# Masking of attention probabilities in the last four steps: two pairs on TensorE, four on GpSimd, 26 on VectorE

## The edit

In steps 32 to 35 TensorE hides two pairs of 32 (before: eight), VectorE 26 (before: 24) and GpSimd four (before: none): pairs 0, 8, 16 and 24 of a step. GpSimd does it with two instructions, a minimum with a large number and a product with an array `keep` (one minus the mask, of the four blocks concerned, written by ScalarE in step 32 by four more instructions). VectorE's masked write becomes one scalar_tensor_tensor, (mask < 0.5) min probability, in steps 16 to 19 as well. The number of buffers goes from six to eight and the lag of the value products from two blocks to three, in steps 32 to 35 alone.

```diff
     def lag(self, u):
-        return 2 if self.tail(u) else 1
+        return 3 if u >= NTB else 2 if self.tail(u) else 1
+
+    def buffers(self, u):
+        return 8 if u >= NTB else 6 if self.tail(u) else 4
 
     def by_vector(self, u, j, p):
-        return self.tail(u) and (2 * j + p) % 4 in ((1, 2, 3) if u >= NTB else (1, 3))
+        return self.tail(u) and (2 * j + p) % 4 in (1, 3) or u >= NTB and (2 * j + p) % 16 not in (0, 4, 8)
+
+    def by_pool(self, u, j, p):
+        return u >= NTB and (2 * j + p) % 8 == 0
...
+        keep = work[:, 0:S // 4].bitcast(FP8).rearrange("p (j q) -> p j q", q=GW)
...
-                    hidden = maskT[g % 2][:, j, c0:GW].bitcast(mybir.dt.uint8).unsqueeze(1).to_broadcast([P, 2, GW - c0])
-                    dve.copy_predicated(prob_at(u, j, p)[:, :, c0:GW], hidden,
-                                        nothing[:, 0:1].unsqueeze(2).to_broadcast([P, 2, GW - c0])).then_inc(cleared, 1)
+                    hidden = maskT[g % 2][:, j, c0:GW].unsqueeze(1).to_broadcast([P, 2, GW - c0])
+                    part = prob_at(u, j, p)[:, :, c0:GW]
+                    dve.scalar_tensor_tensor(part, hidden, 0.5, part, ALU.is_lt, ALU.min).then_inc(cleared, 1)
...
+                def wipe_hidden(u, j, p):
+
+                    g, _ = st.attend(u)
+                    c0 = max(0, j - GT * (g % NG)) * P
+                    part = prob_at(u, j, p)[:, :, c0:GW]
+                    if u == NTB:
+                        pool.wait_ge(kept, j // 4 + 1)
+                    pool.wait_ge(taken["exp"], st.slot[("exp", u, j, p)][1])
+                    link(pool.tensor_scalar(part, part, 3.0e38, None, ALU.min))
+                    pool.tensor_tensor(part, part, keep[:, j // 4, c0:GW].unsqueeze(1).to_broadcast([P, 2, GW - c0]), ALU.mult).then_inc(wiped, 1)
...
+                    part = prob_at(u, j, p)[:, :, c0:GW]
+                    if u == NTB and st.by_pool(u, j, p):
+                        act.activation(keep[:, j // 4, c0:GW], maskT[g % 2][:, j, c0:GW], ACT.Identity, bias=one[:, 0:1], scale=-1.0,
+                                       saturate=False).then_inc(kept, 1)
+                    act.activation(part, ring[slot][:, :, c0:GW], ACT.Exp, scale=float(DK) ** -0.5).then_inc(taken["exp"], 1)
...
-                        later = st.by_vector(u, j, p)
+                        later = st.by_vector(u, j, p) or st.by_pool(u, j, p)
...
+                    if st.by_pool(u, j, 0):
+                        pe.wait_ge(wiped, wiped_upto[u, j, 0])
```

More of the change, by code:

```diff
@@ L629, in attention @@
         weighted = sem("weighted")
-        cleared = sem("cleared")
+        cleared, wiped, kept = sem("cleared"), sem("wiped"), sem("kept")
         counted, ranged, pool_chain = sem("counted"), sem("ranged"), sem("pool_chain")
@@ L675, in attention @@
             chunks.append(chunks[-1] + (st.blocks(a[0]) if a else 0))
-        cleared_upto, place, freed, clears, recent = {}, {}, {}, 0, {}
+        cleared_upto, wiped_upto, place, freed, clears, wipes, recent = {}, {}, {}, {}, 0, 0, {}
         for u in range(GT, st.n):
@@ L681, in attention @@
                     cleared_upto[u, j] = clears
-                    k = min(range(6 if st.tail(u) else 4), key=lambda k: recent.get(k, -1))
+                    wipes += st.by_pool(u, j, p)
+                    wiped_upto[u, j, p] = wipes
+                    k = min(range(st.buffers(u)), key=lambda k: recent.get(k, -1))
                     place[u, j, p], freed[u, j, p] = k, recent.get(k, -1) // 2 + 1
@@ L688, in prob_at @@
             k = place[u, j, p]
-            return prob[:, k] if k < 4 else sc[:, k - 4, PW:].rearrange("p (a q) -> p a q", q=GW)
+            return prob[:, k] if k < 4 else sc[:, k % 2, (PW if k < 6 else 0):(S if k < 6 else PW)].rearrange("p (a q) -> p a q", q=GW)
         dots_upto = {}
@@ L1045, in _ @@
                             foresee(u + 1, e[1] - 3)
+                for u in range(NTB, st.n):
+                    for e in st.plan[u]:
+                        if e[0] == "a" and st.by_pool(u, *e[1:]):
+                            wipe_hidden(u, *e[1:])
             @block.scalar
@@ L1055, in exps @@
                         act.wait_ge(pv_done, freed[u, j, p])
-                    act.activation(prob_at(u, j, p)[:, :, c0:GW], ring[slot][:, :, c0:GW], ACT.Exp, scale=float(DK) ** -0.5).then_inc(taken["exp"], 1)
+                    part = prob_at(u, j, p)[:, :, c0:GW]
[3 more added lines that the diff above has]
+                    act.activation(part, ring[slot][:, :, c0:GW], ACT.Exp, scale=float(DK) ** -0.5).then_inc(taken["exp"], 1)
                 def quad_out(u):
```

## What the kernel has to compute

```python
masked_scores = jnp.where(causal[None], -jnp.inf, idx_scores)
_, top_idx = jax.lax.top_k(masked_scores, K)                       # K = 128
allow = zeros((b, s, s), bool).at[..., top_idx].set(True)
scores = jnp.einsum('bthd,bshd->bhts', q, k) / jnp.sqrt(DK)
scores = jnp.where(allow[:, None], scores, -jnp.inf)
attn = jax.nn.softmax(scores, axis=-1)
out = jnp.einsum('bhts,bshd->bthd', attn, v)
x = x + out @ w_o.T                                                # then x + ffn(layernorm(x))
```

## Where the time went without the edit

| | us |
|---|---|
| Time, median of three (lowest to highest) | 2179.55 (2171.78 to 2181.31) |
| The profiled execution's own time / its span | 2182.98 / 2181.2 |
| Busy in the span: PE / DVE / ACT / POOL | 1747.0 / 1580.2 / 1450.3 / 715.9 |
| Busy from 1800 to 1850: PE / DVE / ACT / POOL | 47.67 / 40.66 / 43.03 / 0.00 |
| Busy from 1850 to 1900: PE / DVE / ACT / POOL | 48.32 / 41.00 / 41.53 / 0.00 |
| Copy of pO (line 1062) that ends step 32 / step 35, start in the span | 1831.59 / 1935.5 |

### Profiler output for the unedited kernel

The page is one execution under the profiler, slowest core; times in us unless marked ns, Lnnn a source line. Parts: engine busy times, 40 slices in busy tenths (PEclk is TensorE's granted clock), DMA queues, the critical chain, the costliest instruction groups (busy, mean ns, idle before and its releaser), DMA issues. The chain is left out here.

```text
span 2181.2 us, 28671 instructions
## 1 busy us (share of the span) xinstructions
PE 1747.0 (80%) x8844; PEld 650.4 (30%) x8844; DVE 1580.2 (72%) x3340; ACT 1450.3 (66%) x2605; POOL 715.9 (33%) x1098
## 2 busy tenths in 40 slices
PE   7994457777787888886897778888888889968996
PEld 4552112232223222332223223222322232223332
DVE  6662568878897888955776886788688878755555
ACT  3441888978775768466887887776577738854441
POOL 5663334433553451032443443355344000000000
PEclk9997558889998999998998879899899999988997
DMA  3538421000000000013324000000000000011002
GB/s 116 175 119 158 76 28 35 13 21 20 11 10 21 18 13 20 8 28 49 40 39 104 19 13 25 20 14 1 31 1 1 1 2 20 1 60 39 0 0 78
DMA packets 81739, 78.91 MB, mean 36 GB/s; under 512 B 10368, under 2 KB 77568, under 8 KB 81456
## 3 DMA queue, kind: packets, MB, share of 16 engines
q1 hardware_dynamic: 81584, 77.05, 14.9%
HBM read 47.87 MB, written 28.57 MB: 35 GB/s over the span
## 5 line engine op out<-in xcount | busy, mean ns | idle before, releaser
L855 DVE CUSTOM_DVE_ANT_0 work<-ring,work 128x1024 bf16<-128x1024 f32 (+7 forms) x768 | 670.2, 910 | 148.8 <-PE ring L1274 133.2
L1056 ACT ACTIVATE prob<-ring 128x1024 f32<-128x1024 f32 (+3 forms) x552 | 475.5, 883 | 281.3 <-PE ring L1200 277.0
L1198 PE MATMUL ring<-Q,K 99*128 99x512 bf16 (+3 forms) x1280 | 429.0, 366 | 77.5 <-ACT prob L1056 24.6
L1274 PE MATMUL ring<-K,Q 96*128 96x512 bf16 (+3 forms) x1264 | 363.9, 378 | 122.1 <-DVE mx L855 54.3
L1017 POOL TENSOR_TENSOR sc<-sc,relu 128x512 f32<-128x512 f32 (+3 forms) x234 | 270.7, 1157 | 326.5 <-DVE relu L844 191.0
L1200 PE MATMUL ring<-maskT,hide 128*128 128x512 fp8e4 x960 | 341.3, 364 | 0.0
L1142 ACT ACTIVATE unread<-sc,small 128x256 fp8e4<-128x256 f32 (+14 forms) x240 | 301.2, 1255 | 13.5 <-POOL small L981 6.1
L1217 PE MATMUL pO<-prob,V 128*32 128x512 f32 (+3 forms) x2208 | 269.0, 562 | 15.8 <-ACT prob L1056 13.4
L1187 PE MATMUL ring<-kiT,qi_t 64*128 64x512 f32 (+3 forms) x624 | 178.5, 652 | 62.0 <-DMA qi_t<-qi_scratch 34.9
L1274 PEld LDWEIGHTS ring<-K,Q 96*128 96x128 bf16 x1264 | 91.5, 100 | 457.6 <-DVE mx L855 192.5
L1198 PEld LDWEIGHTS ring<-Q,K 99*128 99x128 bf16 x1280 | 123.2, 101 | 338.8 <-ACT prob L1056 102.4
(11 more groups left out here) (187 smaller groups left out, 2355.4 us busy)
## 6 DMA issues: line engine op xcount, KB each, us to landing
qk_parts<-stage SPq DMA_DIRECT2D x16, 768.0 KB, 7.4
K<-qk_parts SPq DMA_DIRECT2D x48, 256.0 KB, 10.0
Q<-qk_parts SPq DMA_DIRECT2D x192, 64.0 KB, 2.4
xn<-x_dram SPq DMA_DIRECT2D x8, 512.0 KB, 6.9
qi_scratch<-qi SPq DMA_DIRECT2D x8, 512.0 KB, 3.1
xg<-x_dram SPq DMA_DIRECT2D x8, 512.0 KB, 4.1
x_scratch<-xg SPq DMA_DIRECT2D x8, 512.0 KB, 3.0
x<-x_scratch SPq DMA_DIRECT2D x8, 512.0 KB, 6.0
```

The lines of the kernel that those rows point to most:

```text
L855: dve.tensor_tensor_reduce(out=junk[:, c % 2, 0:w], in0=view(key, w), in1=bias[:, k * PW:k * PW + w], scale=1.0, scalar=-3.0e38, op0=ALU.a ...
L1056: act.activation(prob_at(u, j, p)[:, :, c0:GW], ring[slot][:, :, c0:GW], ACT.Exp, scale=float(DK) ** -0.5).then_inc(taken["exp"], 1)
L1198: mm = pe.matmul(r[:, a, c0:GW], keys(g, h, j * P, P), Q99[g % 2][:, h, c0:GW], start=True, stop=later)
L1274: mm = pe.matmul(r[:, c // 512, 0:cw], Q99[g % 2][0:KR, h, t * P:(t + 1) * P], (first_keys[:, h, :] if u == NT else keys(g, h, k * PW + c, ...
```

## Timing with the edit

Slower: a run takes 1.2% more time than it did.

The time went up: 2203.47 us (median of four, 2199.41 to 2204.55) against 2177.38 us (median of four), a ratio of 1.0118 with a 95% interval of 1.0091 to 1.0146. The profiled execution took 2203.26 us, its span 2201.5 us.

A forecast was written before the change was run, and what follows sets the result against it. No engine alone was taken to bound the last four steps, with ScalarE setting the pace. The terms, -7 + 2 + 2 + 1 - 2 = -4 us, taken as -5, gave 2174 us, between 2163 and 2187.

The forecast's parts named there:

- VectorE's loss beside a busy GpSimd: Last four steps: VectorE's masking takes longer beside a busy GpSimd, counted as 1 us; its 27 us a step hardly change.
- The way to a slower kernel that was named: Last four steps: GpSimd late, stalls of 1 us or more in 16 pairs, VectorE slowed, about 2192 us; slower: chance 0.16.
- The saving from fewer pairs masked on TensorE: Last four steps: six masked pairs of eight leave TensorE each step, so 7 us of ScalarE's 10 us of waits can go.
- value products that follow the scores by three blocks in place of two: End of each of the last four steps: one block more of value products idles ScalarE some 0.5 us, 2 us in all.
- keep, the array that ScalarE writes for GpSimd's product: Step 32: the four instructions that write keep cost ScalarE up to 2 us.
- the faster instruction in steps 16 to 19: Steps 16 to 19: 64 shorter instructions save 5 us of VectorE's time, perhaps 2 us of it on the path.

## Looking back

### Why the prediction was wrong

**The main cause.** The forecast was 2174 us, some 5 us less than before; the kernel took 2203.5 us in place of 2177.4 us. GpSimd's two instructions for a pair, a minimum and a product, read SBUF, and they held up VectorE's masks, which read two tensors from SBUF: a mask that started during the product took 3.02 us in place of 1.21 us, one beside the minimum up to 2.06 us. The four pairs that GpSimd took over cost VectorE 9.4 us a step (27.6 to 37.1 us busy), so that VectorE, which had had 7 us to spare in 34.6 us, set the pace: a step took 40.6 us, and the last four steps 24.4 us more. Without GpSimd's instructions, the four pairs left unmasked, the kernel took 2171.1 us and a step 32.3 us. With those pairs still unmasked, but GpSimd running the same instructions on data that nobody uses or waits for, it took 2203.3 us and 39 to 42 us a step; with GpSimd filling that unused buffer without reading, 2166.9 us and 32.3 us.

**The step that failed: VectorE's loss beside a busy GpSimd, taken as 1 us in all.** It was set by two means of VectorE's masked write in the kernel before, 1.36 us over all steps and 1.31 us in the last four, where GpSimd was idle; VectorE's 27 us a step were to hardly change. The loss measured 38.6 us of VectorE's time over the four steps (129.0 us for 80 full masks, of 1024 elements a partition, in place of 97.5, 14.8 us for the eight of 768 elements in place of 7.6). The means hid it twice: the first was mostly of the very steps without GpSimd, and within steps 16 to 19 only 18 of the 52 full masks started during one of GpSimd's large sums. Single instructions in the trace before had the price. In its timeline of step 17 (start, us):

```profile
1015.96 1.27 POOL L1017 TENSOR_TENSOR sc<-sc,relu 128x512 f32<-128x512 f32 x1 [1.45 <-DVE sc L844]
1016.07 2.33 DVE L864 COPY_PREDICATED sc<-maskT,small 128x1024 f32<-128x1024 uint8 x1
```

The mask took 2.33 us in place of 1.31 us and ended 1.17 us after the sum did: it lost 1.02 us to a sum of 1.27 us over as many elements as half a pair. So did others: the 16 of those masks that started with 0.18 us or more of a sum left all ended 1.16 to 1.20 us after that sum. GpSimd's product goes over a whole pair, so that a loss of some 2 us for each of the 16 pairs, 32 us of VectorE's time, was there to be estimated.

The Trainium skill states the rule: "SBUF — State Buffer", section "Who interferes with whom", says that a VectorE instruction with two inputs in SBUF contends with a GpSimd instruction that reads SBUF, not with one that only writes it, because its second input comes through the read interface that the two engines share. The runs agree: a mask took 3.02 us beside GpSimd's product and 1.22 us beside fills, which only write.

**The way to a slower kernel that was named had the wrong engine in front.** It was TensorE that would wait for GpSimd's late result, 1 us or more in each of the 16 pairs, for 2192 us; a slowed VectorE was named beside it, without a price of its own. TensorE did wait 12.0 us there, but taking that wait away while GpSimd went on working gave nothing back (2203.3 us): TensorE then waited 19.7 us for VectorE's masks (11.7 + 8.0 us). Being late was not the price of GpSimd's part; holding up VectorE was.

**The saving from fewer pairs masked on TensorE was there, with its terms mis-sized.** ScalarE was to wait 7 us less for scores; against this stood 2 us for value products that follow the scores by three blocks in place of two, and 2 us for keep, the array that ScalarE writes for GpSimd's product: 3 us to the good. With GpSimd's instructions alone left out, the last four steps took 143.4 us against 151.3 us, 7.9 us to the good. The saving was set too low: ScalarE's waits for scores, the first of each step apart, fell from 12.6 us to 3.4 us, and steps 33 to 35 each began 0.4 us earlier besides. The two costs were not set too high: ScalarE's waits at the ends of the steps rose from 4.7 us to 7.8 us, and the instructions for keep took ScalarE 3.1 us, the first of them in a time in which it waited anyway. This holds for four pairs that nobody masks; with TensorE masking them, and no keep, a step took 34.1 us against 34.6 us, so that most of the gain needs these pairs to cost nothing anywhere.

**For the faster instruction in steps 16 to 19, 2 us were counted; the runs do not show them.** VectorE's full masks there did become shorter (1.42 to 1.31 us in the mean on the buffers of prob, 1.60 to 1.48 us on those of sc), and its busy time fell by 5.6 us, but these four steps took 227.5 us before and 227.4 us after. In the four other kernels with this instruction they took 223.9 to 228.6 us, so that one execution of each cannot tell 2 us from nothing.

### What to carry to other kernels

An idle engine is not free if its instructions hold up those of the engine that it is to relieve: here the four pairs given to GpSimd cost VectorE 9.4 us a step, as much as nearly eight masks of 1.22 us of its own. Before work is moved between VectorE and GpSimd, look in the trace for single instructions of the one that overlap one of the other, and compare their longest with their shortest; a mean over overlapping and separate ones does not show the price. When a wait for a new helper appears in the profile, let the helper run on data that nobody uses: that tells its lateness from what it does to its neighbours.

### What the runs showed of the hardware

- The hold-up looks like taking turns rather than sharing: a full mask that started during GpSimd's product ended about 1.1 us after it, and each of the 16 products, which all started some 0.4 us before the end of a mask, took 2.25 to 2.27 us. One product that started with no mask under way, in the kernel with GpSimd on other data, took 2.00 us (the last line below), so that a product seems to wait for the mask under way.
- GpSimd's minimum, with one input, holds VectorE up less than its recorded length: masks beside it took at most 2.06 us, although it took 2.77 to 3.54 us, and one that started 0.86 us into it took 1.25 us. The trace does not show which part of it excludes VectorE.
- It can go the other way as well. When GpSimd worked beside the others on other data, one minimum took 9.32 us, three times its usual length. It started in a row of VectorE's masks without a gap, which lost nothing, and ended 2.6 us after the last of them; the step that holds most of it was the shortest of the three (38.8 us). It is a single case. From GpSimd's timeline of that run:

```profile
1882.90 2.98 POOL L1050 TENSOR_SCALAR relu<-relu 128x1024 f32<-128x1024 f32 x1 [1.86 <-ACT sc L1086]
...
1895.32 9.32 POOL L1050 TENSOR_SCALAR relu<-relu 128x1024 f32<-128x1024 f32 x1 [7.08 <-ACT sc L1086]
1904.73 2.00 POOL L1051 TENSOR_TENSOR relu<-relu,work 128x1024 f32<-128x1024 f32 x1
```

- Without a neighbour that reads SBUF the masks are steady: 1.21 to 1.23 us for all 80 full ones, with GpSimd idle or filling.
- VectorE's instructions that read one tensor from PSUM and one from SBUF were not held up. In steps 16 to 19 of the kernel before 14 of them (line 855) started during one of GpSimd's sums, with 0.2 us or more of it left, and took no longer than elsewhere: with 128x512 elements 0.67 to 0.69 us, where those clear of GpSimd took 0.69 us.
